# A second unit of each attention batch turned by VectorE and DMA instead of TensorE, in a two-layer transformer kernel on 8 cores

## The diff under test

- `BY_SQUARES` goes from 1 to 2: two units of each batch go by VectorE, HBM and back, and two by TensorE and ScalarE.
- VectorE turns a unit at lag 2, not 3. In a step it comes right behind the reduction for the scores, ahead of the step's first item (behind it where that item is rows).
- Each unit has a buffer, a store, a set of fetches and semaphores of its own. A store is issued at lag 2, the first unit's fetches behind the second unit's store.
- Loads of weights are split in two and dealt over the steps.
- The second rows of cross-attention stand two steps later, and the `w` and `v` items are dealt anew over the steps.
- `weigh_values` waits for each half of V, and for the squares of each unit, ahead of the half that reads them.

```diff
 UPB = HEADS // HG
-BY_SQUARES = 1
+BY_SQUARES = 2
 BY_PE = UPB - BY_SQUARES
+SQ_RING = 2
 LAYERS = 2
...
-EXP_LAG, T_LAG, PV_LAG, Y_LAG = 1, 3, 4, 5
+EXP_LAG, SQUARES_LAG, T_LAG, PV_LAG, Y_LAG = 1, 2, 3, 4, 5
 
...
 FF_RESIDUAL_AT = {CLOSING: (0, 1), CLOSING + 1: (2, 3), CLOSING + 3: (4, 5), CLOSING + 5: (6, 7)}
-CROSS_W_AT = ([-7] + 4 * [-6] + [-4] + 3 * [-3] + 3 * [-2] + 2 * [-1] + 2 * [1],
-              [2, 3, 4, 4, 5, 5, 6, 7, 8, 8, 9, 9, 10, 11, 12, 13])
+SELF_W_AT = {1: (0, 0, 2, 1, 1, 2, 1, 1), 2: (0, 0, 3, 1, 1, 1, 1, 1), 3: (0, 0, 3, 1, 1, 2, 0, 1)}
+CROSS_W_AT = (2 * [-7] + 3 * [-6] + 3 * [-4] + 3 * [-3] + 2 * [-2] + [-1] + 2 * [1],
+              [2, 2, 4, 5, 5, 6, 6, 7, 9, 9, 10, 10, 12, 13, 14, 17])
 PERIOD = max(FF_Y_AT)
 FIRST_STEP, LAST_STEP = -7, LAYERS * PERIOD
...
                 a = 0
-                for s, count in enumerate((0, 0, 3, 1, 0, 1, 2, 1)):
+                for s, count in enumerate(SELF_W_AT[g]):
                     for _ in range(count):
...
             self.products(cross - 5, L, 1, 1)
-            self.rows(cross + 6, L, 1, 1)
+            self.rows(cross + 8, L, 1, 1)
             for g, steps in enumerate(CROSS_W_AT):
...
                     for half in range(2):
-                        late = 1 if n else half if b % 2 else 0
-                        self.put(base + n * UNITS + b * UPB + 1 + late, ("v", L, n, b, half))
+                        self.put(base + n * UNITS + b * UPB + (2 * half if n else 1 + half * (b % 2)), ("v", L, n, b, half))
 
         order = {"a": 1, "p": 2, "w": 3, "v": 4, "x": 5}
...
         pt = sb("pt", [P, BY_PE, HG * P])
-        sq = sb("sq", [P, SQUARES, BY_SQUARES * HG, SQUARE])
-        pt_sq = sb("pt_sq", [P, SQUARES, BY_SQUARES * HG, SQUARE])
+        sq = sb("sq", [P, SQ_RING, SQUARES, HG * SQUARE])
+        pt_sq = sb("pt_sq", [P, BY_SQUARES, SQUARES, HG * SQUARE])
         ot = sb("ot", [P, 2, CHUNKS // 2, P])
...
             else:
                 engine.wait_ge(turned, turned_by_pe(k))
+
+        def squares_no(k):
+
+            return k // UPB * BY_SQUARES + k % UPB
 
         def moved_by(ab):
...
+
+            def load_raw_part(L, n, half, part):
+
+                cols = CHUNKS // 2 * (P + PHASES[n].E)
+                start, stop = part * cols // 2, (part + 1) * cols // 2
+                sp.dma_start(raw[:, half * cols + start:half * cols + stop], wqk[n][L, half, :, start:stop]).then_inc(raw_in[half], 16)
...
-            def move_squares(L, n, b):
-
-                ab = att_batch(L, n, b)
-                sp.wait_ge(squares_turned, (ab + 1) * BY_SQUARES)
-                squares = PHASES[n].squares
-                if ab:
-                    sp.wait_ge(moved, moved_by(ab - 1))
-                sp.dma_start(turns[:, 0:squares], sq[:, 0:squares].rearrange("p j h c -> p j (h c)")).then_inc(stored, 16)
-                sp.wait_ge(stored, 16 * (ab + 1))
-                if ab:
-                    sp.wait_ge(pv, 2 * ab)
+            def store_squares(L, n, b, q, k):
+
+                squares, m = PHASES[n].squares, squares_no(k)
+                sp.wait_ge(squares_turned, m + 1)
+                if k >= UPB:
+                    sp.wait_ge(moved[q], moved_by(k // UPB - 1))
+                sp.dma_start(turns[q, :, 0:squares], sq[:, m % SQ_RING, 0:squares]).then_inc(stored[q], 16)
+
+            def fetch_squares(L, n, b, q, k):
+
+                squares, j_rows = PHASES[n].squares, PHASES[n].J
+                sp.wait_ge(stored[q], 16 * (k // UPB + 1))
+                if k >= UPB:
+                    sp.wait_ge(pv, 2 * att_batch(L, n, b))
                 for j in range(squares):
-                    rows = min(SQUARE, (PHASES[n].J - j * SQUARE + 15) // 16 * 16)
-                    sp.dma_start(pt_sq[j * SQUARE:j * SQUARE + rows].rearrange("c i h x -> c i (h x)"),
-                                 turns[:, j].rearrange("(i c) x -> c i x", i=SQUARES)[0:rows]).then_inc(moved, 16)
-
+                    rows = min(SQUARE, (j_rows - j * SQUARE + 15) // 16 * 16)
+                    sp.dma_start(pt_sq[j * SQUARE:j * SQUARE + rows, q],
+                                 turns[q, :, j].rearrange("(i c) x -> c i x", i=SQUARES)[0:rows]).then_inc(moved[q], 16)
+
+            RAW_PARTS_AT = (UNITS + 20, UNITS + 21, UNITS + 24, UNITS + 25)
             for S in STEPS:
                 L, T = divmod(S, PERIOD)
                 if L < LAYERS and S >= 0:
-                    if T == 0:
-                        sp.wait_ge(item_made, done("p", L, 0, 1, 1))
-                        load_raw(L, 1, 0)
-                        load_raw(L, 1, 1)
-                    if T == 2:
+                    if T in (0, 1):
+                        if T == 0:
+                            sp.wait_ge(item_made, done("p", L, 0, 1, 1))
+                        load_raw_part(L, 1, T, 0)
+                        load_raw_part(L, 1, T, 1)
+                    if T == 4:
                         splits_done(("wv", L, 0, 1))
                         if L:
                             sp.wait_ge(ff_y, L * B)
                         load_wv(L, 1)
-                    if T == 3 and L:
+                    if T in (5, 8) and L:
                         sp.wait_ge(y_half, 2 * att_batch(L, 0, 0))
-                        load_wo(L, 1)
-                    if T == 28:
-                        sp.wait_ge(item_made, done("p", L, 1, 1, 1))
-                        sp.dma_start(raw_f, w1[L]).then_inc(f1_in, 16)
-                    if T == 28 and L + 1 < LAYERS:
+                        load_wo_part(L, 1, T // 8)
+                    if T in (28, 29):
+                        if T == 28:
+                            sp.wait_ge(item_made, done("p", L, 1, 1, 1))
+                        load_w1_part(L, T - 28)
+                    if T == 32 and L + 1 < LAYERS:
                         splits_done(("wv", L, 1, 1))
                         load_wv(L + 1, 0)
-                    if T == UNITS + 12 and L + 1 < LAYERS:
+                    if T in (UNITS + 12, UNITS + 13) and L + 1 < LAYERS:
                         sp.wait_ge(y_half, 2 * att_batch(L, 1, 0))
-                        load_wo(L + 1, 0)
-                    if T == UNITS + 19 and L + 1 < LAYERS:
+                        load_wo_part(L + 1, 0, T - UNITS - 12)
+                    if T in RAW_PARTS_AT and L + 1 < LAYERS:
                         splits_done(("f1", L, 0, 1))
-                        load_raw(L + 1, 0, 0)
-                        load_raw(L + 1, 0, 1)
-                unit = unit_at(S - T_LAG)
-                if unit and unit[3] == BY_SQUARES - 1:
-                    move_squares(*unit[:3])
+                        half, part = divmod(RAW_PARTS_AT.index(T), 2)
+                        load_raw_part(L + 1, 0, half, part)
+                unit = unit_at(S - SQUARES_LAG)
+                if unit and unit[3] < BY_SQUARES:
+                    L, n, b, q, k = unit
+                    store_squares(*unit)
+                    if q:
+                        fetch_squares(L, n, b, q - 1, k - 1)
+                    if q == BY_SQUARES - 1:
+                        fetch_squares(*unit)
             STORES = (FG, B - 2, B)
             start = 0
...
                     pe.wait_ge(item_out, done("p", L, 0, 1, 1))
-                pe.wait_ge(item_out, done("v", L, n, b, 1))
                 for half in range(2):
-                    if half == 0:
-                        pe.wait_ge(moved, moved_by(ab))
+                    pe.wait_ge(item_out, done("v", L, n, b, half))
+                    for u in (2 * half, 2 * half + 1):
+                        if u < BY_SQUARES:
+                            pe.wait_ge(moved[u], moved_by(ab))
                     for h in range(half * HEADS // 2, (half + 1) * HEADS // 2):
                         u, t, col = h // HG, h % HG, h % (HEADS // 2) // 2 * P
-                        turned_h = pt_sq[0:J, :, h, :] if u < BY_SQUARES else pt[0:J, u - BY_SQUARES, t * P:(t + 1) * P]
+                        turned_h = pt_sq[0:J, u, :, t * SQUARE:(t + 1) * SQUARE] if u < BY_SQUARES else pt[0:J, u - BY_SQUARES, t * P:(t + 1) * P]
                         ins = nc.tensor.matmul(ot_ps[half][DH * (h % 2):DH * (h % 2) + DH, col:col + P],
                                                v_sb[0:J, ab % VRING, h * DH:(h + 1) * DH], turned_h, start=True, stop=True)
...
 
-                ab, squares = att_batch(L, n, b), PHASES[n].squares
+                squares, m = PHASES[n].squares, squares_no(k)
                 dve.wait_ge(probs_normed, k + 1)
-                if q == 0 and ab:
-                    dve.wait_ge(stored, 16 * ab)
-                nc.vector.transpose(sq[:, 0:squares, HG * q:HG * (q + 1), :].rearrange("p j t c -> p t j c"),
+                if m >= SQ_RING:
+                    before, times = (m - SQ_RING) % BY_SQUARES, (m - SQ_RING) // BY_SQUARES + 1
+                    dve.wait_ge(stored[before], 16 * times)
```

(36 more changed lines are left out.)

## The computation

```python
for L in range(2):                       # x [64, 128, 128], ctx [64, 77, 96]
    x = attn(ln1(x), ln1(x)) + x         # 16 heads of 64, keys: the same 128 rows
    x = attn(ln2(x), ctx) + x            # 16 heads of 64, keys: 77 context rows
    h = ln3(x) @ Wp + bp                 # 128 -> 2 * 512
    a, gate = split(h, 2)
    x = a * gelu(gate) @ Wf + bf + x

def attn(xq, xc):
    q, k, v = xq @ Wq, xc @ Wk, xc @ Wv  # [.., 16, 64]
    p = softmax(q @ k.T * 64 ** -0.5)
    return (p @ v) @ Wo + bo
```

## Baseline

| | before |
|---|---|
| measured time, median of 3 | 435.31 us |
| time of the profiled execution | 434.61 us |
| its span, slowest core (4) | 432.8 us |
| spans of all cores | 431.4 to 432.8 us |
| TensorE busy, matmuls / weight loads | 420.8 us (97%) / 377.8 us (87%) |
| VectorE busy | 313.7 us (72%) |
| ScalarE busy | 333.0 us (77%) |
| GpSimd busy | 171.1 us (40%) |
| granted TensorE clock | 1.00 (0.999 on core 6) |
| DMA | 25.98 MB, 19.7% of 16 engines' span |

### One profiled run, no edit

How to read it: one execution, slowest core, us unless ns; L and a number is a source line. 1 busy time by engine, 2 the same in 40 slices (tenths; PEclk the granted TensorE clock), 3 DMA queues, 4 the chain that set the end, 5 groups by cost and what they waited for, 6 DMA issues and landing times.

```text
span 432.8 us, 10613 instructions; the slowest of 8 cores (431.4 to 432.8 us)
## 1 busy us (share of the span) xinstructions
PE 420.8 (97%) x3574; PEld 377.8 (87%) x3574; DVE 313.7 (72%) x780; ACT 333.0 (77%) x1343; POOL 171.1 (40%) x220
## 2 busy tenths in 40 slices
PE   7989999999999999999999999999999999999997
PEld 7878888888997998888988889898899898898897
DVE  2978777797767866865779876869776777676554
ACT  2787887888887888886367978788898788889722
POOL 2546553424232754531222546434433332635220
PEclk9999999999999999999999999999999999999999
DMA  7932011110410134110022111110131111111101
GB/s 194 243 116 63 32 27 48 50 52 29 142 46 17 41 95 144 39 53 17 0 86 87 48 51 51 48 48 28 27 97 51 35 35 37 35 52 50 35 3 48
DMA packets 24374, 25.98 MB, mean 60 GB/s; under 512 B 3648, under 2 KB 19520, under 8 KB 24320
## 3 DMA queue, kind: packets, MB, share of 16 engines
q1 hardware_dynamic: 24320, 25.30, 19.7%
HBM read 17.42 MB, written 7.86 MB: 58 GB/s over the span
## 4 chain that ended last, share of the span: by engine, by line
PE 86%; DVE 5%; DMA 3%; ACT 3%; issue 1%; SPq 1%; POOL 1%; DVEq 0%
PE ot_ps L716 14%; PE ot_ps L728 13%; PE it_ps L560 9%; PE tr_ps L695 9%; PE it_ps L562 8%; PE it_ps L561 8%; PE sc_ps L560 7%; PE sc_ps L561 6%; PE sc_ps L562 6%; PE tr_ps L743 2%; DMA x<-in_x 2%; PE ot_ps L743 2%; PE it_ps L618 1%; ACT probs L835 1%; PE it_ps L580 1%
## 5 line engine op out<-in xcount | busy, mean ns | idle before, releaser
L547 POOL TENSOR_TENSOR probs<-probs,rrec 128x308 f32<-128x308 f32 (+1 forms) x128 | 111.5, 871 | 193.6 <-DVE rrec L1001 193.3
L835 ACT ACTIVATE probs<-sc_ps,nmax 128x128 f32<-128x128 f32 (+1 forms) x512 | 170.8, 355 | 2.5 <-DVE nmax L977 2.1
L835 ACT ACTIVATION_READ_ACCUMULATOR probs<-sc_ps,nmax 128x1 f32 x512 | 109.4, 214 | 0.0
L886 DVE TENSOR_TENSOR w_lo<-it_ps,w_hi 128x312 fp32r<-128x312 f32 (+1 forms) x128 | 73.7, 583 | 34.0 <-ACT w_hi L809 32.6
L809 ACT CAST w_hi<-it_ps 128x312 fp32r<-128x312 f32 (+1 forms) x128 | 64.8, 510 | 29.4 <-PE it_ps L562 26.4
L977 DVE TENSOR_REDUCE nmax<-sc_ps 128x4 f32<-128x308 f32 (+1 forms) x128 | 73.3, 573 | 10.2 <-PE sc_ps L562 9.5
L846 ACT COPY pt<-tr_ps 128x512 f32<-128x512 f32 (+1 forms) x96 | 56.9, 593 | 18.3 <-PE tr_ps L695 17.3
L728 PE MATMUL ot_ps<-wo_sb,ot 128*128 128x128 f32 x512 | 64.7, 275 | 0.0
L728 PEld LDWEIGHTS ot_ps<-wo_sb,ot 128*128 128x128 f32 x512 | 60.8, 192 | 0.0
L695 PE MATMUL tr_ps<-ident,probs 128*128 128x128 f32 (+1 forms) x384 | 57.7, 272 | 0.0
L560 PE MATMUL sc_ps<-w_hi,xt_hi 128*128 128x312 f32 (+1 forms) x128 | 51.5, 402 | 2.3 <-ACT probs L835 2.3
(11 more groups left out here) (100 smaller groups left out, 772.7 us busy)
## 6 DMA issues: line engine op xcount, KB each, us to landing
pt_sq<-turns SPq DMA_DIRECT2D x96, 64.0 KB, 2.0
turns<-sq SPq DMA_DIRECT2D x16, 256.0 KB, 2.0
turns<-sq SPq DMA_DIRECT2D x16, 192.0 KB, 1.9
raw<-in_wqk SPq DMA_DIRECT2D x4, 512.0 KB, 5.8
wo_sb<-in_wo SPq DMA_DIRECT2D x4, 512.0 KB, 8.0
raw<-in_wqk SPq DMA_DIRECT2D x4, 448.0 KB, 8.8
hid<-in_wv SPq DMA_DIRECT2D x2, 512.0 KB, 6.8
raw<-in_w SPq DMA_DIRECT2D x2, 512.0 KB, 4.6
```

The costliest lines, as they stand in the source:

```text
L547: nc.gpsimd.tensor_tensor(pr, pr, rrec[:, k % PRING, :].unsqueeze(2).to_broadcast([P, HG, J]), ALU.mult).then_inc(probs_normed, 1)
L835: ins = nc.scalar.activation(probs[:, k % PRING, t, 0:ph.J], sc_ps[k % 2][:, t * ph.JP:t * ph.JP + ph.J], ACT.Exp, bias=nmax[:, k % PRING, ...
L886: nc.vector.tensor_tensor(w_lo[:, w_slot(g), cols], src[:, 0:ph.HI * ph.GJ], w_hi[:, w_slot(g), cols].bitcast(F32), ALU.subtract).then_inc ...
```

## On the chip

Change in run time: -2.9%.

The changed kernel takes 423.20 us (median of 4 runs, 421.58 to 423.57) against 435.39 us before: a ratio of 0.971 with a 95% interval of 0.968 to 0.974, faster by 12.2 us. In the profiled execution (423.27 us) the slowest core, 5, has a span of 421.1 us.

A forecast was written before the change was run, and what follows sets the result against it. The prediction took TensorE, busy for 420.8 of 432.8 us, to bound the kernel. 435.3 - 16 for the transposes = 419.3 us; with 3.5 us given back about 423 us, range 417.5 to 429.

The forecast's parts named there:

- I take 16 us: TensorE's transposes: removing 128 of 384 saves 19.2 us at most, 15.9 us by the pace of the loads; 16 us taken.
- The moved rows and W items change no amounts of work: Rows and W items dealt to other steps: the amounts of work stay the same; no term in the sum.
- Giving back 3.5 us: Added back to 419.3 us for new short waits on VectorE and on late squares, making about 423 us.
- New waits on VectorE: All 64 turns stand near the head of a step, ahead of correction items freeing TensorE's banks; part of the 3.5 us.
- The second unit's pair must fit: Store (2.0 us) and fetch (assumed as long) must fit between turning and weighing four steps later, a step about 3 us.
- its way to the other side: VectorE: half of 64 turns, 620 ns each, become TensorE waits, 20 us against 16; about 439 us; chance of slower 0.07.
- Halving keeps each load in front of a fetch for less time: Weight loads split in two: each stands in front of a fetch for less time; no size of its own given.
- VectorE at 79%, 333 us: VectorE gains 32 turns, 19.8 us, going from 313.7 to about 333 us, some 79% of 420 us; still not the bound.
- off the path: ScalarE loses 32 copies of 593 ns, 19 us, said to lie off the path.

## Afterwards

### Why the prediction was right, and where its steps were off

The kernel became faster by 12.2 us, from 435.4 to 423.2 us. The main cause is that TensorE, busy for 97% of the span and so the bound, no longer makes a third of the transposes of probabilities. With the whole change but one unit by squares, as before, the kernel took 432.5 us; with the second unit's transposes on TensorE and their copies on ScalarE gone and, but for the first batch, nothing put on VectorE and the DMA queue for them, it took 419.8 us. So the removed work is worth 12.7 us, the rest of the change 2.1 us, and the second unit's turning, store and fetches cost 3.4 us, or 2.3 us if ratios to the kernel before are compared and not times.

The forecast was 423 us, made up of 435.3 less 16 for the transposes plus 3.5 given back, and nothing for the new order. The mechanism was right, but that the total came out to the microsecond is in part luck: two of its terms were off in ways that cancel. (The three measured terms, -2.1 - 12.7 + 3.4, make -11.4 us; the direct comparison has -12.2 us, with an interval of 11.4 to 13.8 us. The kernel before was 0.7 us faster beside the experiments than beside the changed kernel, which is most of the gap.)

- **"I take 16 us" for the transposes: too much.** They were worth 12.7 us, with ScalarE's copies included. The forecast divided the busy time of the transposes' weight loads, 47.7 us, by three. A busy row counts a group of four from its first start to its last end, while the next group already begins inside: in the trace of the kernel before, a group of transposes busy for 0.60 us starts at 168.80 us and the products behind it at 169.24 us. The chain of waits counts each stretch once, and it was there to be read: on core 4 before, the transposes held 8.7% of 432.8 us, 37.7 us for 96 groups, so 12.6 us for the 32 that go.

```profile
by line: PE ot_ps L716 14.0%; PE ot_ps L728 13.2%; PE it_ps L560 9.2%; PE tr_ps L695 8.7%; PE it_ps L562 8.4%; PE it_ps L561 8.3%; PE sc_ps L560 6.8%; PE sc_ps L561 5.6%; PE sc_ps L562 5.6%; PE tr_ps L743 1.7%; DMA x<-in_x 1.7%; PE ot_ps L7
```

  Such groups, taken from start to start at 0.44 us, would make 14.1 us, also too much. The Trainium skill, Perfetto Trace Analysis, in its opening note on judging how close a kernel is to the engine's limit, calls matmul busy time a bad metric because matmuls are pipelined, and names the busy share of the weight loads instead. As a price of removed work the runs agree on the first, 19.2 us against 12.7; the weight-load row, 15.9 us, was too high as well.

- **"The moved rows and W items change no amounts of work": true, and the wrong question.** They change when TensorE waits. With one unit by squares the rest of the change gave 2.1 us. With two units, undoing the dealing alone cost 3.8 us (427.0 against 423.2 us; 5.1 us by the ratios): TensorE's waits for the exponentials went from 1.7 to 3.1 us and those of rows for a correction item from nothing to 2.9 us, on every core alike.

- **Giving back 3.5 us: about the right size, the cause only half.** 3.4 us were measured by the times, 2.3 us by the ratios. New waits on VectorE were named first, but an undisturbed core pays almost nothing for it: with the second unit's turning and transfers left out, the fastest core went from 416.8 to 416.4 us. The cost is on cores where squares come late: in the profiled execution four of the eight waited for them, 0.5 to 2.0 us in all. On the slowest they came late once, TensorE waited 1.1 us, and then the clock stood below full for about 4 us, 1.7 us more; on another two waits of 1.0 us left the clock at 1.000. The time of an execution is that of the slowest of eight cores, so it pays for this whichever core it hits.

- **"The second unit's pair must fit" in time: it mostly does, by one step, and that was the real danger.** The forecast took it for a fit, with late squares only a part of the 3.5 us, and put its way to the other side on VectorE, 439 us. The danger was elsewhere, and bigger. With both units turned one step later, all else as in the change, the kernel took 438.2 us, slower than before, with 13 waits for squares, 14.2 us on the slowest core. With two units by squares in the kernel before, and nothing else changed, it took 489.2 us: 24 waits for squares, 38.4 us, and a mean clock of 0.93. Without the earlier turning (12.5 us instead of 8.3 us from the second unit's turning to the products) the exchange does not pay. The store for each unit and the place at the head of the step were not tried alone; between the two kernels just named lie these, the dealing, the halved loads and the waits for each half.

- **"Halving keeps each load in front of a fetch for less time": no effect.** With the loads whole the kernel took 421.5 us, ratio to before 0.969 (0.967 to 0.971) against 0.971 (0.968 to 0.974).

- **VectorE at 79%, 333 us: nearly.** It came to 327.9 us, 78%: the row of turns grew by 21.0 us, the engine's busy time by 14.2 us. That ScalarE's 17 us less are off the path was not tested alone.

What stays open: why core 5's fetch was late while core 4's was not in the same batch. Slow landings were up to 5.2 us on core 5 and 3.7 us on core 4, at a DMA share of some 0.6 in that stretch. Both cores issued a load of output weights right behind the six fetches there, so this load alone is not the difference; no run separates the traffic of the other cores from it.

### What to carry to other kernels

Price work that leaves a saturated TensorE by its share of the chain of waits, not by its busy row: the matmul row promised 19 us, the weight-load row 16, the chain 12.6, and 12.7 came. When work goes to an engine and a queue that have room, their busy time is not the price; the latency of the detour is, so count the time from the producer to the consumer and start the detour earlier before anything else. A detour by DMA with only a step of slack is paid on whichever core is late, and it can be paid once more by the clock behind the wait.

### What the runs showed of the hardware

- Short waits can cost TensorE more than themselves. Some 2 us behind one wait of 1.1 us the granted clock was 0.69, 0.50, 0.50 and 0.60 in four stretches of 1 us, though the engine was busy in all of them. With two units by squares in the old order, 24 waits of together 38.4 us, the mean clock over the span was 0.93, and the clock's share, 34 us, was nearly as large as the waits. Not each wait does it: a core of the changed kernel with two waits for squares of 2.0 us together kept 1.000.
- A store of 192 KB took 1.9 us to land at the median and one of 256 KB 2.0 us; the store of both units together took 2.3 us with 384 KB and 2.6 us with 512 KB. The Trainium skill, DMA: Bandwidth & Descriptors, in its anatomy of one DMA on GpSimd's path, puts the fixed part at about 2.0 us, with the bytes over 436 GB/s on top. By that a store of 256 KB would take some 2.6 us, an estimate by the figures of the Trainium skill; these stores go by SyncE's queue and took 2.0 us, so they agree in the order of size only. With twice the traffic of squares the median landing of a fetch went only from 2.0 to 2.2 us, the longest, on the slowest core, from 4.2 to 5.2 us.
- In the profiled execution of the kernel before, all eight cores ran TensorE at 97% busy with a granted clock of 0.999 to 1.000.
